# Last stage of a graph-network kernel: GpSimd scales every fourth tile, VectorE takes one tile of eight from ScalarE

## The chip, the cores and the metric

The kernel runs on one core of one Trainium2 chip. The metric is the device time of one execution in microseconds (us). A core has five engines with queues of their own: TensorE (PE, with PEld for its weight loads), VectorE (DVE), ScalarE (ACT), GpSimd (POOL) and SyncE (SP, which here only issues DMAs). They meet through semaphores: an instruction adds to one when it is done, and another queue waits until a count is reached. Everything queued behind a waiting instruction on the same engine waits too.

## The reference, cut to what matters

```python
# x [50000,128] f32; edge_attr [25000,128]; u and the weights are small
sums = segment_sum(edge_attr, src); v_e = sums / max(cnt, 1)
out = concat([x, v_e, u[batch]], axis=1)
for W, b, g, bt in three layers:
    out = bn(relu(out @ W.T + b), g, bt)      # bn: over all 50000 rows
y = x + out
return (y - mean(y)) / sqrt(var(y) + 1e-5)    # LayerNorm over the 128 features of a row
```

The last stage does the third layer's batch normalisation, the sum with x and the LayerNorm.

## The kernel before, in words

The 50000 rows are 98 tiles of 512 columns (`NH = 98`): on each of 128 partitions a tile holds 4 rows of 128 features (`HT = 4`); the last two tiles have 106 partitions. The output of layer 2 lies transposed in SBUF (`hcol(q)`). The last stage treats tile q, in slot s = q % 8, with one PSUM bank for each slot:

- SP (`load_x2`, L501) loads x of tile q+6 into `zcol`, and stores (`store`, L508) tile q-7, in one order: load, store, load, store. A load waits for the normalisation of tile q+1; a store waits in `applied` (L320) until its tile is finished.
- ACT normalises tile q+1 into one of two stage buffers (`normalise`, L786).
- PE (`total3`, L1298) adds x and transposes y back into PSUM bank s. First it waits in `applied` for tile q-8, whose bank it takes. For slots 3 and 7 (`dve_adds`) it only transposes, and DVE adds x into SBUF (`residual`, L1037).
- DVE takes the statistics of 4 rows (`ln_stats`, L1050).
- POOL works on a pair of tiles, 2k and 2k+1, in small operations of 128x8: `moments` (L602) turns the statistics into variances (L611 to L623). ACT takes the root (`ln_sqrt`, L792), DVE the reciprocal (`rstd`, L1057), and POOL multiplies the mean with it (`shift`, L625, its operation at L629). POOL's order is shift(k-1), moments(k), shift(k), moments(k+1), and so on (`pairs`, L631). Its first four pairs are written out, the rest stand in a loop of four pairs. All other engines have loops of eight tiles.
- `ln_apply` is the last scaling and shift, 4 instructions of 128x128 for a tile, one for each row group. Even tiles are ACT's, from PSUM (L798), six tiles after their number. Odd tiles are DVE's, four tiles after (L1062): slots 1 and 5 from PSUM, slots 3 and 7 from SBUF.

The order on DVE for tile q is: residual(q) if s is 3 or 7; the apply of tile q-4 if s is odd, or the reciprocal for tile q-4's pair if s is even; statistics of q. On ACT: the root for tile q-5's pair if s is odd; normalise q+1; the apply of tile q-6 if s is even.

Of the kernel before, what the change touches and what calls it, by code (L numbers as in the profile page):

```python
# [7 lines left out]
def gnn_resnorm_kernel(nc, x, src, edge_attr, u, W0, b0, W1, b1, W2, b2, g0, bt0, g1, bt1, g2, bt2, table, out):  # L8
# [23 lines left out]
    ALU = mybir.AluOpType  # L32
# [3 lines left out]
    N, D = x.shape  # L36
# [4 lines left out]
    NBF = N // BN  # L41
# [3 lines left out]
    HT = 4  # L45
# [15 lines left out]
    BEHIND = 7  # L61
    AHEAD = 6
    PART = 76
    BANKS = 8
    PER = 4
# [15 lines left out]
    o_full = out[0:NBF * BN, :].rearrange("(g p s i) f -> p s g (i f)", p=P, s=2, i=HT)  # L81
    o_last = out[NBF * BN:N, :].rearrange("(p s i) f -> p s (i f)", s=2, i=HT)
# [7 lines left out]
    with ctx:  # L90
# [3 lines left out]
        def sem(name):  # L94
            return ctx.enter_context(nc.semaphore(name))
# [27 lines left out]
        lnm = oneh[:, 1, P:P + 4 * 5 * 2 * HT].rearrange("p (a k i) -> p a k i", a=4, k=5)  # L123

        ps = ctx.enter_context(nc.psum_tensor("ps", [P, 8, 512], fp32))
# [3 lines left out]
        with sa:  # L129
# [73 lines left out]
        out_w = [sem(f"out_w{i}") for i in range(4)]  # L203
# [8 lines left out]
        posf_ok, late_ok, late_sum, dump_ok = sem("posf_ok"), sem("late_ok"), sem("late_sum"), sem("dump_ok")  # L212
        turn = sem("turn")
        act_turn = sem("act_turn")
        xT_done, xT_ready, mx_done, oh0_ready, mz_done, st0 = (
            sem("xT_done"), sem("xT_ready"), sem("mx_done"), sem("oh0_ready"), sem("mz_done"), sem("st0"))
        f_zero, f_in, f_got, f_done = sem("f_zero"), sem("f_in"), sem("f_got"), sem("f_done")
# [1 line left out]
            sem("f_T"), sem("f_Tc"), sem("f_P"), sem("f_Pc"), sem("f_keys"), sem("f_row"), sem("f_idx"), sem("f_C"),  # L219
            sem("f_sum"), sem("fch"))  # L220
        f_sameok = sem("f_sameok")
        lna_ready, lnv_ready = sem("lna_ready"), sem("lnv_ready")
        lnrs_ok, lnm1_ok, lnm2_ok, lnm3_ok = sem("lnrs_ok"), sem("lnm1_ok"), sem("lnm2_ok"), sem("lnm3_ok")
        eps_ok = sem("eps_ok")
        mm = [None, sem("mm1"), sem("mm2")]
# [5 lines left out]
        y_ready, sum_done, res_ready, lnst_ok, lnv_ok, lnsd_ok, lnr_ok = (  # L231
            sem("y_ready"), sem("sum_done"), sem("res_ready"), sem("lnst_ok"), sem("lnv_ok"), sem("lnsd_ok"),
            sem("lnr_ok"))
# [6 lines left out]
        def np_(q):  # L240
            return PL if isinstance(q, int) and q >= NHF else P
# [34 lines left out]
        def zcol(q):  # L276


            if isinstance(q, int):
                if q < AHEAD:  # L280
                    return xr[:, q, :] if q < PER else tabr[:, q - PER, 0:HC]
                return h[:, (q - AHEAD) * HC:(q - AHEAD + 1) * HC]
            return h[:, bass.ds((q - AHEAD) * HC, HC)]
# [28 lines left out]
        def dve_adds(s):  # L312

            return s % PER == 3

        def pair(q, s):

            return (q - s % 2) // 2

        def applied(eng, q):  # L320

            q, odd = q
            if not (isinstance(q, int) and q < 0):
                eng.wait_ge(lnv_ready if odd else lna_ready, (q - odd) // 2 + 1)

        def blocks(eng, step, peel=1):

# [44 lines left out]
        def _(sp):  # L372
# [123 lines left out]
            def rows_of(full, last, q, k):  # L496
                if isinstance(q, int):
                    return last[:, q % 2, :] if q >= NHF else full[:, q // NBF, q % NBF, :]
                return full[:, k, bass.ds(q - k * NBF, 1), :]
# [6 lines left out]
                sp.dma_start(zcol(q)[0:np_(q), :], rows_of(x_full, x_last, q, k)).then_inc(x2_in[s], 16)  # L506

            def store(q, s, k=None):  # L508
                applied(sp, (q, s % 2))
                sp.dma_start(rows_of(o_full, o_last, q, k), zcol(q)[0:np_(q), :]).then_inc(out_w[s], 16)  # L510

            sp.wait_ge(mz_done, NH)
            sp.wait_ge(add_done, NBF)
# [6 lines left out]
            def move(q, s, k=None):  # L520
                if not (isinstance(q, int) and q + AHEAD >= NH):
                    load_x2(q + AHEAD, (s + AHEAD) % BANKS, k)
                if not (isinstance(q, int) and q < BEHIND):
                    store(q - BEHIND, (s - BEHIND) % PER, k)

            for k in range(2):
                for q in range(k * NBF, k * NBF + 2 * BANKS):
# [6 lines left out]
            for q in range(NHF, NH + BEHIND):  # L534
                if q < NH:
                    move(q, q % BANKS)
                else:
                    store(q - BEHIND, (q - BEHIND) % PER)
            for s in range(PER):
                sp.wait_ge(out_w[s], 16 * len(range(s, NH, PER)))  # L540

# [2 lines left out]
        def _(pool):  # L544
# [4 lines left out]
            for b in range(EB):  # L549
                last = nc.gpsimd.memset(most[:, b * BI:(b + 1) * BI], LEVEL[b] - 0.5)  # L550
# [51 lines left out]
            def moments(k, r, last):  # L602
                pn = PL if last else P
                me, mo = lnst[0:pn, r % 2, :, 1], lnst[0:pn, r % 2, :, 4]
                ve, vo = lnst[0:pn, r % 2, :, 2], lnst[0:pn, r % 2, :, 5]
                nmean, v, d = (lnm[0:pn, r, i, :] for i in range(3))
                pool.wait_ge(lnst_ok, 2 * k + 2)
                applied(pool, (2 * k - BANKS, 0))
                applied(pool, (2 * k - BANKS + 1, 1))
                pool.sem_inc(turn, 1)  # L610
                nc.gpsimd.tensor_tensor(d, me, mo, ALU.subtract)  # L611
                nc.gpsimd.tensor_tensor(v, ve, vo, ALU.add)
                nc.gpsimd.tensor_tensor(nmean, me, mo, ALU.add).then_inc(lnm1_ok, 1)
                pool.wait_ge(lnm1_ok, k + 1)
                pool.sem_inc(turn, 1)
                nc.gpsimd.tensor_tensor(d, d, d, ALU.mult)
                nc.gpsimd.tensor_scalar(nmean, nmean, -0.5, None, ALU.mult).then_inc(lnm2_ok, 1)
                pool.wait_ge(lnm2_ok, k + 1)
                pool.sem_inc(turn, 1)
                nc.gpsimd.tensor_scalar(d, d, D / 4.0, None, ALU.mult).then_inc(lnm3_ok, 1)  # L620
                pool.wait_ge(lnm3_ok, k + 1)
                pool.sem_inc(turn, 1)
                nc.gpsimd.tensor_tensor(v, v, d, ALU.add).then_inc(lnv_ok, 1)  # L623

            def shift(k, r, last):  # L625
# [2 lines left out]
                pool.sem_inc(turn, 1)  # L628
                nc.gpsimd.tensor_tensor(lnm[0:pn, r, 4, :], lnm[0:pn, r, 0, :], lnm[0:pn, r, 3, :], ALU.mult).then_inc(lnr_ok, 1)  # L629

            def pairs(k, r):  # L631
                if not (isinstance(k, int) and k == 0):
                    shift(k - 1, (r - 1) % 4, False)
                moments(k, r, isinstance(k, int) and k == NBF)

            for k in range(4):
                pairs(k, k)
            with pool.Fori(1, NBF // 4) as it:
                for r in range(4):
                    pairs(it * 4 + r, r)  # L640
            pairs(NBF, NBF % 4)
            shift(NBF, NBF % 4, True)


        @block.scalar
        def _(act):
# [162 lines left out]
            def final(q, s):  # L809
                some = lambda k: not (isinstance(q, int) and (q < k or q - k >= NH))  # L810
                if s % 2 and some(5):
                    ln_sqrt(q - 5, (s - 5) % BANKS)
                if some(-1):
                    normalise(q + 1, (s + 1) % BANKS)
                if s % 2 == 0 and some(6):
                    ln_apply(q - 6, (s - 6) % BANKS)

            halves(act, final, peel=2, per=BANKS)
# [5 lines left out]
        def _(dve):  # L824
# [237 lines left out]
            def ln_apply(q, s):  # L1062
                dve.wait_ge(lnr_ok, pair(q, s) + 1)
                pn, r = np_(q), s // 2
                for j in range(HT):
                    c, i = slice(j * D, (j + 1) * D), s % 2 * HT + j
                    v = zcol(q)[0:pn, c]
                    last = nc.vector.tensor_scalar(v, v if dve_adds(s) else ps[0:pn, s, c], lnm[0:pn, r, 3, i:i + 1], lnm[0:pn, r, 4, i:i + 1], ALU.mult, ALU.add)  # L1068
                last.then_inc(lnv_ready, 1)

            def final(q, s):
                some = lambda k: not (isinstance(q, int) and (q < k or q - k >= NH))
                if dve_adds(s) and some(0):
                    residual(q, s)
                if some(0):
                    stats_may(q, s)
                if s % 2 and some(4):
                    ln_apply(q - 4, (s - 4) % BANKS)
                if s % 2 == 0 and some(4):
                    rstd(q - 4, (s - 4) % BANKS)  # L1080
                if some(0):
                    ln_stats(q, s)
# [7 lines left out]
        def _(pe):  # L1090
# [206 lines left out]

            def total3(q, s):  # L1298

                applied(pe, (q - BANKS, s % 2))  # L1300
                pn = np_(q)
                if not dve_adds(s):
                    x2_there(pe, q, s)
                    nc.tensor.matmul(ps[0:pn, s, :], ident[0:pn, 0:pn], zcol(q)[0:pn, :], start=True, stop=False,  # L1304
                                     skip_group_check=True)
                pe.wait_ge(y_ready, q + 1)
                for j in range(HT):
                    y, dst = stage[:, s % 2, j * pn:(j + 1) * pn], ps[0:pn, s, j * P:(j + 1) * P]
                    if dve_adds(s):
                        last = nc.tensor.transpose(dst, y, ident[:])  # L1310
                    else:
                        last = nc.tensor.matmul(dst, y, ident[:], start=False, stop=j == HT - 1, skip_group_check=True)  # L1312
                last.then_inc(sum_done, 1)
# [28 lines left out]
```

## Time and profile before

| | us |
|---|---|
| Median of 3 runs | 870.99 |
| Lowest and highest | 869.47 and 875.76 |
| The profiled execution | 872.11 |
| Its span | 870.2 |
| PE, DVE, ACT, POOL busy in the span | 775.0, 683.4, 517.3, 331.2 |

The profile records one execution. "Busy" counts an engine's running instructions; two instructions that overlap by a little are both counted with their full duration in "mean ns", so a group of four is best read from its start to the start of the next group. A number in square brackets on a row is the idle time before it, and whom the engine waited for.

### The profile page before, as it was taken

What the parts mean: (1) busy time and instruction counts of PE and PEld (TensorE: products, weight loads), DVE (VectorE), ACT (ScalarE), POOL (GpSimd) and SP (SyncE); (2) the same over time, 40 slices, a digit from 0 to 9 for tenths busy, and PEclk for the clock granted to TensorE, in tenths of its full rate; (3) what the DMA queues carried; (4) which work ended last, traced back from release to release, by engine and by line L of the source; (5) the groups of instructions that cost most, each with busy time, mean ns of one, the idle gap of its engine ahead of it and who ended that gap; (6) DMA issues with size and microseconds to landing.
All of it is one profiled execution on the core that took longest, in us unless ns stands there. A gap on an engine that the chain in (4) does not pass through costs nothing.

```text
span 870.2 us, 18870 instructions
## 1 busy us (share of the span) xinstructions
PE 775.0 (89%) x3988; PEld 518.0 (60%) x3988; DVE 683.4 (79%) x2327; ACT 517.3 (59%) x965; POOL 331.2 (38%) x669
## 2 busy tenths in 40 slices
PE   5698999998993499999999889998999899999990
PEld 3477888886872276677676544443444466666660
DVE  6586888886862288888888668886888699999993
ACT  2143545544551055555555457875788689999992
POOL 1377767776777232332232200000000045544541
PEclk9898999999996599999999899998999999999996
DMA  9998978884333366666666420000000179999972
GB/s 293 287 331 296 296 245 249 266 269 151 110 112 90 105 190 190 202 194 193 199 195 178 142 85 0 0 0 1 0 0 0 34 239 329 326 323 320 324 285 106
DMA packets 72699, 155.67 MB, mean 179 GB/s; under 512 B 11856, under 2 KB 12840, under 8 KB 72670
## 3 DMA queue, kind: packets, MB, share of 16 engines
q1 hardware_dynamic: 66398, 142.45, 52.0%
q0 software_dynamic: 6272, 12.91, 4.5%
q8 instruction: 9, 0.15, 0.1%
q14 instruction: 20, 0.16, 0.1%
HBM read 90.62 MB, written 64.69 MB: 178 GB/s over the span
## 4 chain that ended last, share of the span: by engine, by line
PE 41%; DVE 13%; DMA 5%; issue 3%; ACT 1%; POOL 1%; DVEq 1%; SPq 1%; POOLq 0%; ACTq 0%
PE ps L1289 20%; PE ps L1243 8%; DVE oneh L1054 6%; PE ps L1239 5%; DMA xr<-r_rows 3%; PE ps L1231 3%; DVE h L1068 3%; PE ps L1224 3%; DMA h<-in_x 1%; DVE h L1041 1%; PE ps L1312 1%; PE ps L1304 1%; DVE stats L978 1%; POOL edge_table L567 0%; DVE oneh L1060 0%
## 5 line engine op out<-in xcount | busy, mean ns | idle before, releaser
L567 POOL DMA_INDIRECT edge_table<-rows,posI x196 | 189.2, 965 | 96.1 <-issue 75.4
L978 DVE BATCH_NORM_STATS2 stats<-h (+1 forms) x288 | 197.0, 690 | 32.2 <-ACT h L778 31.1
L1289 PE MATMUL ps<-h,oneh 128*128 (+1 forms) x384 | 170.3, 606 | 5.8 <-DVE oneh L1022 5.8
L970 DVE SCALAR_TENSOR_TENSOR oneh<-lo_row,tabr,ps 128x128 f32<-128x128 f32 (+1 forms) x392 | 109.8, 343 | 63.3 <-PE ps L1243 41.1
L778 ACT ACTIVATE h<-ps,bias 128x512 f32 (+1 forms) x192 | 131.9, 687 | 41.7 <-PE ps L1289 34.9
L861 DVE CUSTOM_DVE_ANT_0 junk<-ohh,ps 128x392 bf16<-128x392 bf16 x196 | 109.7, 560 | 48.2 <-PE ps L1156 46.6
L1289 PEld LDWEIGHTS ps<-h,oneh 128*128 128x128 f32 x384 | 74.3, 195 | 98.2 <-issue 94.2
L596 POOL TENSOR_TENSOR h<-h,xr 128x512 f32 (+1 forms) x48 | 60.8, 1267 | 157.0 <-ACT xr L736 141.2
L1243 PEld LDWEIGHTS ps<-oneh,tabr 128*128 128x128 f32 x784 | 101.9, 196 | 25.0 <-issue 24.0
L1243 PE MATMUL ps<-oneh,tabr 128*128 128x128 f32 (+1 forms) x784 | 106.0, 279 | 0.0
L1312 PEld LDWEIGHTS ps<-ident,stage 128*128 128x128 f32 (+1 forms) x592 | 76.7, 193 | 44.4 <-ACT stage L789 25.4
L725 ACT ACTIVATE stage<-ps 128x512 f32<-128x512 f32 (+1 forms) x50 | 29.7, 594 | 122.6 <-PE ps L1224 122.6
L611 POOL TENSOR_TENSOR oneh<-oneh 128x8 f32<-128x8 f32 (+1 forms) x49 | 10.2, 208 | 198.1 <-DVE oneh L1054 191.4
L1312 PE MATMUL ps<-ident,stage 128*128 128x128 f32 (+1 forms) x592 | 81.2, 281 | 2.5 <-ACT stage L789 2.4
L1304 PE MATMUL ps<-h,ident 128*128 (+2 forms) x138 | 72.9, 610 | 8.8 <-ACT h L803 6.8
L789 ACT ACTIVATE stage<-h,bn_c,bn_a 128x512 f32 (+1 forms) x96 | 74.2, 803 | 6.5 <-PE ps L1312 5.7
L1156 PE MATMUL ps<-ohh,before 128*128 128x392 bf16 x196 | 66.7, 340 | 5.8 <-DVE ohl L856 5.8
L803 ACT ACTIVATE h<-ps,oneh 128x128 f32 (+2 forms) x184 | 68.1, 446 | 2.9 <-POOL oneh L629 2.9
L1054 DVE BATCH_NORM_STATS2 oneh<-ps 128x6 f32<-128x128 f32 (+1 forms) x296 | 63.2, 276 | 5.5 <-PE ps L1312 5.5
L855 DVE TENSOR_SCALAR ohh<-hi_row,hiF 128x392 bf16<-128x392 f16 x196 | 67.1, 343 | 0.3
L1159 PE MATMUL ps<-ohh,ohl 128*128 128x392 bf16 x196 | 66.6, 340 | 0.0
L1148 PE MATMUL ps<-ohh,notbefore 128*128 128x392 bf16 x196 | 66.3, 338 | 0.1
(149 smaller groups left out, 1173.7 us busy)
## 6 DMA issues: line engine op xcount, KB each, us to landing
xr<-in_x SPq DMA_DIRECT2D x100, 256.0 KB, 4.3
tabr<-edge_table SPq DMA_DIRECT2D x98, 258.0 KB, 2.9
h<-in_x SPq DMA_DIRECT2D x90, 256.0 KB, 4.2
out<-h SPq DMA_DIRECT2D x90, 256.0 KB, 4.4
edge_table<-zero SPq DMA_DIRECT2D x28, 790.1 KB, 11.3
er<-in_edge_attr SPq DMA_DIRECT2D x24, 512.0 KB, 6.5
edge_table<-zero SPq DMA_DIRECT2D x2, 1580.2 KB, 12.0
edge_table<-rows,posI POOLq DMA_INDIRECT x196
```

The source lines that it names most:

```text
L567: pool.indirect_dma_start(out=table[:, :], out_offset=bass.IndirectOffsetOnAxis(ap=posI[0:tp(t), t:t + 1], axis=0), in_=rows[0:tp(t), b % ...
L778: nc.scalar.activation(hcol(q), ps[:, s, 0:HT * pn], ACT.Relu, bias=bias[:, l:l + 1]).then_inc(hr[l], 1)
L789: nc.scalar.activation(stage[:, s % 2, 0:HT * pn], hcol(q), ACT.Identity, bias=bn_c[:, 2:3], scale=bn_a[:, 2:3]).then_inc(y_ready, 1)
L803: last = nc.scalar.activation(zcol(q)[0:pn, c], ps[0:pn, s, c], ACT.Identity, bias=lnm[0:pn, r, 4, i:i + 1], scale=lnm[0:pn, r, 3, i:i + 1])
L861: nc.vector.tensor_tensor_reduce(out=junk[0:p, i % 2, :], in0=ohh[0:p, i % 4, :], in1=ps[0:p, i % 2, 0:NT], scale=1.0, scalar=0.0, op0=ALU ...
L970: last = nc.vector.scalar_tensor_tensor(out=oneh[:, s % 2, c], in0=lo1_row[:, 0:pn], scalar=tabr[:, s, j * RW + D:(j + 1) * RW], in1=ps[:, ...
L978: nc.vector.bn_stats(dst, hcol(q)).then_inc(stl[l], 1)
L1054: last = nc.vector.bn_stats(lnst[0:pn, s // 2 % 2, s % 2 * HT + j, :], z[0:pn, j * D:(j + 1) * D])
L1243: last = nc.tensor.matmul(ps[:, 4 + s, j * pn:(j + 1) * pn], tabr[:, s, j * RW:j * RW + D], oneh[:, s % 2, j * P:j * P + pn], start=not x_ ...
L1289: nc.tensor.matmul(ps[:, s, 0:HT * pn], WS, hcol(q), start=True, stop=True).then_inc(mm[l], 1)
L1304: nc.tensor.matmul(ps[0:pn, s, :], ident[0:pn, 0:pn], zcol(q)[0:pn, :], start=True, stop=False, skip_group_check=True)
L1312: last = nc.tensor.matmul(dst, y, ident[:], start=False, stop=j == HT - 1, skip_group_check=True)
```

## The change

The apply of slots 3 and 7 goes from DVE to POOL, which does it in SBUF, in place, with a semaphore of its own (`lnp_ready`). The apply of slot 6 goes from ACT to DVE, from PSUM, at s == 3 and five tiles after its number. So of eight tiles ACT applies 0, 2, 4, DVE 1, 5, 6, and POOL 3, 7. `applied` asks the semaphore of the tile's engine. POOL's loop is gone: all 49 pairs are written out.

```diff
+        def applier(s):
+            return {0: (lna_ready, 3, 1), 2: (lna_ready, 3, 2), 4: (lna_ready, 3, 3),
+                    1: (lnv_ready, 3, 1), 5: (lnv_ready, 3, 2), 6: (lnv_ready, 3, 3),
+                    3: (lnp_ready, 2, 1), 7: (lnp_ready, 2, 2)}[s]
+        def applied(eng, q, s):
             if not (isinstance(q, int) and q < 0):
-                eng.wait_ge(lnv_ready if odd else lna_ready, (q - odd) // 2 + 1)
+                done, each, nth = applier(s)
+                eng.wait_ge(done, (q - s) // BANKS * each + nth)
...
+            def ln_apply(k, r):                       # POOL
+                pool.wait_ge(lnr_ok, k + 1)
+                pool.sem_inc(turn, 1)
+                q = 2 * k + 1
+                for j in range(HT):
+                    v, i = zcol(q)[:, j * D:(j + 1) * D], HT + j
+                    last = nc.gpsimd.tensor_scalar(v, v, lnm[:, r, 3, i:i + 1], lnm[:, r, 4, i:i + 1], ALU.mult, ALU.add)
+                last.then_inc(lnp_ready, 1)
             def pairs(k, r):
                 if not (isinstance(k, int) and k == 0):
                     shift(k - 1, (r - 1) % 4, False)
                 moments(k, r, isinstance(k, int) and k == NBF)
+                if not (isinstance(k, int) and k == 0) and r % 2 == 0:
+                    ln_apply(k - 1, (r - 1) % 4)
-            for k in range(4):
-                pairs(k, k)
-            with pool.Fori(1, NBF // 4) as it:
-                for r in range(4):
-                    pairs(it * 4 + r, r)
-            pairs(NBF, NBF % 4)
+            for k in range(NBF + 1):
+                pairs(k, k % 4)
...
-                if s % 2 == 0 and some(6):
+                if s in (0, 2, 6) and some(6):        # ACT
                     ln_apply(q - 6, (s - 6) % BANKS)
...
-                if s % 2 and some(4):                 # DVE
+                if s in (1, 5) and some(4):
                     ln_apply(q - 4, (s - 4) % BANKS)
+                if s == 3 and some(5):
+                    ln_apply(q - 5, (s - 5) % BANKS)
+                if s == 7 and not isinstance(q, int):
+                    dve.sem_inc(dve_turn, 1)
...
-                applied(pe, (q - BANKS, s % 2))
+                applied(pe, q - BANKS, s)
```

## Rows read from the trace of the kernel before

**Rows 1.** Windows of the last stage: engines' busy us, PEclk, DMA share, GB/s.
```profile
702.00:727.85 25.85, 24.64 (x139) 17.07 (x138) 25.11 (x109) 24.99 (x57) 11.90 (x60) 1.00 0.89 295
753.70:779.55 25.85, 24.43 (x138) 16.80 (x137) 25.45 (x109) 25.13 (x57) 12.94 (x65) 1.00 0.96 329
```
**Rows 2.** Timeline of DVE, eight tiles: start, us, line, instructions, [idle before].
```profile
769.65 0.67 DVE L1041 TENSOR_TENSOR h<-ps,h 128x512 f32 x1
770.36 1.11 DVE L1068 TENSOR_SCALAR h<-h,oneh  x4
771.39 0.86 DVE L1054 BATCH_NORM_STATS2 oneh<-h 128x6 f32 x4
772.17 0.18 DVE L1060 RECIPROCAL oneh<-oneh 128x8 f32<-128x8 f32 x1
...
773.03 1.35 DVE L1068 TENSOR_SCALAR h<-ps,oneh 128x128 f32 x4
774.30 0.88 DVE L1054 BATCH_NORM_STATS2 oneh<-ps 128x6 f32<-128x128 f32 x4
775.17 0.20 DVE L1060 RECIPROCAL oneh<-oneh 128x8 f32<-128x8 f32 x1
...
778.70 0.18 DVE L1060 RECIPROCAL oneh<-oneh 128x8 f32<-128x8 f32 x1
...
782.57 0.67 DVE L1041 TENSOR_TENSOR h<-ps,h 128x512 f32 x1
```
**Rows 3.** Timeline of all engines in the loop: one POOL pair and its chain.
```profile
774.60 0.20 POOL L623 TENSOR_TENSOR oneh<-oneh 128x8 f32<-128x8 f32 x1 [0.18 <-POOL oneh L620]
774.84 0.30 ACT L795 ACTIVATE oneh<-oneh,eps 128x8 f32<-128x8 f32 x1
775.55 0.20 POOL L629 TENSOR_TENSOR oneh<-oneh 128x8 f32<-128x8 f32 x1 [0.75 <-DVE oneh L1060]
775.91 0.21 POOL L611 TENSOR_TENSOR oneh<-oneh 128x8 f32<-128x8 f32 x1 [0.15 <-issue]
776.88 1.11 DVE L1068 TENSOR_SCALAR h<-h,oneh  x4 [0.17 <-DVE h L1041]
777.21 0.31 POOL L620 TENSOR_SCALAR oneh<-oneh 128x8 f32<-128x8 f32 x1 [0.19 <-POOL oneh L617]
```
**Rows 4.** Timeline of POOL in its written-out pairs, ahead of its loop.
```profile
707.97 0.20 POOL L629 TENSOR_TENSOR oneh<-oneh 128x8 f32<-128x8 f32 x1 [1.26 <-DVE oneh L1060]
708.13 0.21 POOL L611 TENSOR_TENSOR oneh<-oneh 128x8 f32<-128x8 f32 x1
...
709.85 0.20 POOL L623 TENSOR_TENSOR oneh<-oneh 128x8 f32<-128x8 f32 x1 [0.18 <-POOL oneh L620]
```
**Rows 5.** Groups of POOL's instructions, whole span: count, busy us, mean ns.
```profile
L596 POOL TENSOR_TENSOR h<-h,xr 128x512 f32 x44 | 55.7, 1266 | 127.8 <-ACT xr L736 127.8
L617 POOL TENSOR_SCALAR oneh<-oneh 128x8 f32<-128x8 f32 x48 | 11.1, 232 | 0.1
L611 POOL TENSOR_TENSOR oneh<-oneh 128x8 f32<-128x8 f32 x48 | 10.0, 208 | 198.1 <-DVE oneh L1054 191.4 <-issue 1.9
L546 POOL IOTA iot<- 128x392 int32 x1 | 0.5, 451 | 0.0
L548 POOL IOTA dump_i<- 128x196 int32 x1 | 0.3, 288 | 0.0
```
**Rows 6.** Timeline of the stage's end, all engines.
```profile
838.02 0.29 SPq L506 DMA_DIRECT2D h<-in_x  x1
849.42 1.08 PE L1304 MATMUL ps<-h,ident 106*106 106x512 f32 x2 [1.33 <-DMA h<-in_x]
856.07 0.20 POOL L623 TENSOR_TENSOR oneh<-oneh 106x8 f32<-106x8 f32 x1 [0.18 <-POOL oneh L620]
857.02 0.20 POOL L629 TENSOR_TENSOR oneh<-oneh 106x8 f32<-106x8 f32 x1 [0.75 <-DVE oneh L1060]
857.25 1.50 ACT L803 ACTIVATE h<-ps,oneh 106x128 f32<-106x128 f32 x4 [0.65 <-POOL oneh L629]
```

More of the change, by code:

```diff
@@ L214, in gnn_resnorm_kernel @@
         act_turn = sem("act_turn")
+        dve_turn = sem("dve_turn")
         xT_done, xT_ready, mx_done, oh0_ready, mz_done, st0 = (
@@ L221, in gnn_resnorm_kernel @@
         f_sameok = sem("f_sameok")
-        lna_ready, lnv_ready = sem("lna_ready"), sem("lnv_ready")
+        lna_ready, lnv_ready, lnp_ready = sem("lna_ready"), sem("lnv_ready"), sem("lnp_ready")
         lnrs_ok, lnm1_ok, lnm2_ok, lnm3_ok = sem("lnrs_ok"), sem("lnm1_ok"), sem("lnm2_ok"), sem("lnm3_ok")
@@ L318, in pair @@
             return (q - s % 2) // 2
-        def applied(eng, q):
-            q, odd = q
+        def applier(s):
[3 more added lines that the diff above has]
+        def applied(eng, q, s):
             if not (isinstance(q, int) and q < 0):
-                eng.wait_ge(lnv_ready if odd else lna_ready, (q - odd) // 2 + 1)
+                done, each, nth = applier(s)
+                eng.wait_ge(done, (q - s) // BANKS * each + nth)
         def blocks(eng, step, peel=1):
@@ L508, in store @@
             def store(q, s, k=None):
-                applied(sp, (q, s % 2))
-                sp.dma_start(rows_of(o_full, o_last, q, k), zcol(q)[0:np_(q), :]).then_inc(out_w[s], 16)
+                applied(sp, q, s)
+                sp.dma_start(rows_of(o_full, o_last, q, k), zcol(q)[0:np_(q), :]).then_inc(out_w[s % PER], 16)
             sp.wait_ge(mz_done, NH)
@@ L523, in move @@
                 if not (isinstance(q, int) and q < BEHIND):
-                    store(q - BEHIND, (s - BEHIND) % PER, k)
+                    store(q - BEHIND, (s - BEHIND) % BANKS, k)
             for k in range(2):
@@ L537, in _ @@
                 else:
-                    store(q - BEHIND, (q - BEHIND) % PER)
+                    store(q - BEHIND, (q - BEHIND) % BANKS)
             for s in range(PER):
@@ L607, in moments @@
                 pool.wait_ge(lnst_ok, 2 * k + 2)
-                applied(pool, (2 * k - BANKS, 0))
-                applied(pool, (2 * k - BANKS + 1, 1))
+                applied(pool, 2 * k - BANKS, 2 * r)
+                applied(pool, 2 * k - BANKS + 1, 2 * r + 1)
                 pool.sem_inc(turn, 1)
@@ L1067, in ln_apply @@
                     v = zcol(q)[0:pn, c]
-                    last = nc.vector.tensor_scalar(v, v if dve_adds(s) else ps[0:pn, s, c], lnm[0:pn, r, 3, i:i + 1], lnm[0:pn, r, 4, i:i + 1], ALU.mult, ALU.add)
+                    last = nc.vector.tensor_scalar(v, ps[0:pn, s, c], lnm[0:pn, r, 3, i:i + 1], lnm[0:pn, r, 4, i:i + 1], ALU.mult, ALU.add)
                 last.then_inc(lnv_ready, 1)
```

## The prediction

> **What bounds the kernel now.** The change touches only the last stage, so I read the windows of that stage first, then the timelines of its engines in the loop, then the groups of POOL. In a window of 25.85 us DVE is busy for 25.45, ACT for 25.13, PE for 24.43, and the DMA engines for 96% at 329 GB/s; POOL alone has room, with 12.94 us, and the granted clock is 1.00 [rows 1]. With four resources this full, the timeline must say which one sets the pace. On DVE every group starts as the one before ends: from one residual at 769.65 to the second after it at 782.57, eight tiles take 12.92 us [rows 2]. DVE sets the pace.
>
> POOL's idle time is deceptive. Its work is a ring: the variances leave it (L623, ends 774.80), ACT's root starts at 774.84, DVE's reciprocal at 775.17, and POOL goes on with L629 at 775.55 [rows 2, 3]. So 0.37 us from L623's end to the reciprocal and 0.38 from there to L629: 0.75 us is the least the ring takes outside POOL, and one wait in two is already that short. POOL cannot begin the moments of the next pair before it has done the shift of this one. Anything put behind the moments competes with this ring, not with an idle engine.
>
> **The change part by part, for eight tiles.** DVE loses two SBUF applies, 770.36 to 771.39 and the like, 1.03 us each by their starts. It gains one PSUM apply, 773.03 to 774.30, 1.27 us, and the statistics behind a PSUM apply take 0.87 where those behind an SBUF apply take 0.78 [rows 2]. Net: -2.06 + 1.27 + 0.09 = -0.70, so DVE needs 12.92 - 0.70 = 12.22 us. It is uneven, though. From one reciprocal to the next DVE now takes 3.00 us (772.17 to 775.17) or 3.53 (775.17 to 778.70, with a residual); the four of a loop come to 12.92, so the other one with a residual is about 3.4 [rows 2]. After the change they are 3.0, 2.4 (slots 6, 7: no apply), 3.0 and 3.8 (slots 2, 3: residual and the new PSUM apply).
>
> ACT loses four instructions of 0.45 us of its 12.6 busy, PE does what it did, and the two wait less for a bank. PE is busy 24.43 of 25.85, at most 12.2 of 12.92 us [rows 1]. All this lies under DVE's or POOL's time and is costed at nothing; without that cover PE could not pass 12.2 us, about DVE's own new bound. SP issues the same DMAs in the same order. Its store of a POOL tile waits for POOL and holds the load behind it, but that store comes seven tiles after its number, and POOL ends its apply less than five after, so I cost it at nothing. If that cover goes, a late load stalls PE, as one does for 1.33 us at the stage's end [rows 6].
>
> POOL's loop is gone. In the loop L611 starts 0.36 us after L629, written out 0.16, and from L629's start to L623's end a written-out pair takes 2.08 us [rows 3, 4]. I use 2.08; that is 0.2 us saved per pair. The added cost is one apply of four TENSOR_SCALAR of 128x128 in every second pair. The trace has no such shape. Bounds from POOL's rows: a TENSOR_SCALAR of 8 columns takes 232 ns; a second input and output stream costs (1266 - 208)/504 = 2.10 ns per column (L596 against L611), a stream that is only written (451 - 288)/196 = 0.83 ns (the two IOTAs) [rows 5]. One input and one output lie between: 232 + 120 x 0.83 = 332 ns and 232 + 120 x 2.10 = 484 ns, middle 408. The two scalars now come from SBUF instead of the instruction, which no row prices: at nothing 408, at most a few tens of ns by what 8 columns of a second input do (they don't show: 208 against 232). I take 450 ns, and keep 332 and, for the unpriced scalars, 550 as the ends. Neighbours on POOL overlap by some 0.04 us (708.13 is 0.16 after 707.97, whose duration is 0.20) [rows 4], so an apply holds POOL for A = 4 x 0.45 - 0.17 = 1.63 us (1.16 to 2.03).
>
> There is a gain in it which the durations show: while DVE's SBUF apply runs from 776.88, POOL's L620 takes 0.31 us instead of 0.23 [rows 3]. Such applies are gone after the change, so I let POOL's new instructions run undisturbed. The Trainium skill (SBUF — State Buffer, section Who interferes with whom) says that a VectorE operation in a two-port mode, as tensor_scalar in SBUF may enter, blocks GpSimd for its whole length, while one with at most one SBUF input outside these modes does not. By that rule, the trace's 0.31 us agrees, and the sum stays undisturbed too.
>
> **The sum.** Call the reciprocal of slots 6 and 7 time 0. DVE's 3.8 us make the next one at 3.8, and its 3.0 us the one after at 6.8; POOL's first apply fits in that stretch as long as A is below 1.9. Then 0.38 to L629, 2.08 of shift and moments, A, 2.08 again, 0.37 to the reciprocal: 6.8 + 0.38 + 2.08 + A + 2.08 + 0.37 = 11.71 + A. With A = 1.63 that is 13.34 us for eight tiles, 0.42 over the 12.92 of now, though DVE would need but 12.22. DVE waits for POOL at the reciprocal of slots 6 and 7. Above A = 1.9 both applies bind: 2 x (2.08 + A + 2.08 + 0.75) = 9.82 + 2A.
>
> From 706 us, where the loop's pace begins, to the last load at 838.02 [rows 6] there are 132/12.92 = 10.2 groups of eight: +4.3 us. Behind that load the end is a fixed chain (11.4 us until PE uses it, then the last tiles and stores), with one thing added: the apply of tile 95 stands between the last L623, which ends at 856.27, and the last L629, 0.75 later [rows 6]. It lengthens that gap to A, +0.9. Total +5.2 us. The profiled execution took 872.11, a span of 870.2 and 1.9 around it, and is 1.1 over the median; 870.99 + 5.2 = 876.2, which I give as 876.
>
> The Trainium skill (GPSIMD Engine Reference, section 3.1) prices a well-made GpSimd loop at about 1.8 cycles per element at 1.2 GHz and keeps elementwise work on VectorE as the rule. An estimate from that page for 120 more columns is 0.18 us, an instruction of 0.41 us, A = 1.48 and +3.5 us in all; no run here shows it yet.
>
> **The rivals.** (a) POOL's apply is cheap enough to vanish in the ring's wait, and DVE paces alone: 12.22 us, -0.70 x 10.2 = -7.1, 864. For it: POOL is idle half of the time. Against: even 332 ns give 11.71 + 1.16 = 12.87, which is 870; it takes under 250 ns for each instruction.
> (b) Slower by over 1%: the scalars from SBUF make an instruction dear. At 550 ns A is 2.03, both applies bind, 9.82 + 4.06 = 13.88, +0.96 x 10.2 + 1.3 = +11, 882. It decides from about 520 ns. For it: nothing in the trace has SBUF scalars on POOL. Against: the slope it needs is at or over that of two inputs, 2.10 ns. It ends on the other side of the bound, as one mechanism. At 600 ns it would be 9.82 + 4.46 = 14.28, 886.
> (c) The DMA engines, at 96% [rows 1], cap any gain: then a cheap POOL apply gives about 871, not 864. Against: this only matters where (a) holds, and 4 more per cent would still be 12.4 us.
> (d) The change does nothing measurable, as POOL's price is 332 to 370 ns and its wait just eats DVE's gain: 870 to 873. This is the low end of my own case.
>
> **How the numbers follow.** About 1%, 8.7 us, is what a measurement of this kernel can tell from no change. My case with (d), POOL pacing at 332 to 520 ns, 870 to 879: 0.56. (a): 0.09, two thirds of it within 1%, as 864 is only 0.8% below. (b): 0.30. (c): 0.05, within 1%. Beyond 1% faster remains 0.05 with unforeseen help to ACT and PE; so faster 0.05, same 0.64, slower 0.31. The range of 8 in 10 runs from 866, between (a) and my low end, to 886, (b) at 600 ns; my case alone is 870 to 879.
>
> **What the profile would show.** A POOL TENSOR_SCALAR of 128x128 at 0.33 to 0.52 us, 96 of them; L629 directly behind them in every second pair, with no wait, and 0.75 us of wait in the others; DVE idle at its reciprocal for ACT's root, about 1 us in eight tiles; no POOL operation of 0.31 us any more; ACT with over 1 us of idle in eight tiles. I am wrong if DVE shows no idle time (then (a)), if POOL's instruction is over 0.52 us (then (b)), or if stores or PE wait for POOL's apply, which I costed at nothing.

## The result, and the profile after

| | before | after |
|---|---|---|
| Median of 17 runs, us | 870.9 | 878.2 |
| Lowest and highest | 865.2 and 876.5 | 870.5 and 882.0 |
| The profiled execution | 872.11 | 870.49 |

The ratio is 1.0086, 95% interval 1.0061 to 1.0112: by this ratio the changed kernel is 7.5 us slower (5.3 to 9.8). The forecast was 876, the range 866 to 886, and within 1% the likeliest. The profiled execution after happens to be the fastest of its 17, because the stages ahead of the last one were quicker in it: bn_c, which opens the last stage, is ready at 682.1 us instead of 690.3. So the two traces must be compared inside the last stage. From bn_c to the end it takes 179.9 us before and 186.5 after. In the trace of before the stage also opens at a lower granted clock, 0.77 for its first 7.4 us against 1.00 after. From the third tile's statistics on, behind that, it is 172.45 against 180.73 us: 8.3 us longer.

POOL's groups in the last stage of the changed kernel (busy us, mean ns, idle before). The first is the new one; nothing like it stood in [rows 5]:

```profile
L644 POOL TENSOR_SCALAR h<-h,oneh 128x128 f32<-128x128 f32 x92 | 40.0, 448 | 0.3 <-issue 0.3
L627 POOL TENSOR_SCALAR oneh<-oneh 128x8 f32<-128x8 f32 x47 | 10.9, 231 | 9.0 <-POOL oneh L624 9.0
```

448 ns, where the forecast had 450. L627 is the L620 of before: its longest was 318 ns there ([rows 3] has one of 0.31) and is 233 ns now, with a mean of 231.

The timeline of POOL after, in the loop of the other engines (L630 is the L623 of before, L636 the L629, L644 the apply):

```profile
769.67 0.20 POOL L636 TENSOR_TENSOR oneh<-oneh 128x8 f32<-128x8 f32 x1 [0.82 <-DVE oneh L1074]
...
771.61 0.20 POOL L630 TENSOR_TENSOR oneh<-oneh 128x8 f32<-128x8 f32 x1 [0.18 <-POOL oneh L627]
771.80 1.74 POOL L644 TENSOR_SCALAR h<-h,oneh 128x128 f32<-128x128 f32 x4
773.51 0.20 POOL L636 TENSOR_TENSOR oneh<-oneh 128x8 f32<-128x8 f32 x1
...
776.53 0.20 POOL L636 TENSOR_TENSOR oneh<-oneh 128x8 f32<-128x8 f32 x1 [0.93 <-DVE oneh L1074]
...
780.37 0.20 POOL L636 TENSOR_TENSOR oneh<-oneh 128x8 f32<-128x8 f32 x1
...
782.25 0.20 POOL L630 TENSOR_TENSOR oneh<-oneh 128x8 f32<-128x8 f32 x1 [0.18 <-POOL oneh L627]
```

From shift to shift it is 3.84 us with an apply between and 3.02 without. 3.84 is pure POOL work: 2.14 to the end of L630, and 1.70 from there to the next shift, in which the four applies run without a gap. Only every second shift still waits for DVE's reciprocal, against every one before.

The timeline of DVE after, to be set beside [rows 2]:

```profile
769.30 0.18 DVE L1074 RECIPROCAL oneh<-oneh 128x8 f32<-128x8 f32 x1
...
770.16 0.67 DVE L1055 TENSOR_TENSOR h<-ps,h 128x512 f32 x1
...
773.06 0.19 DVE L1074 RECIPROCAL oneh<-oneh 128x8 f32<-128x8 f32 x1
...
774.08 1.37 DVE L1082 TENSOR_SCALAR h<-ps,oneh 128x128 f32 x4
...
776.17 0.18 DVE L1074 RECIPROCAL oneh<-oneh 128x8 f32<-128x8 f32 x1
...
777.03 0.67 DVE L1055 TENSOR_TENSOR h<-ps,h 128x512 f32 x1
...
779.04 0.20 DVE L1074 RECIPROCAL oneh<-oneh 128x8 f32<-128x8 f32 x1 [0.30 <-ACT oneh L809]
779.16 0.84 DVE L1068 BATCH_NORM_STATS2 oneh<-ps 128x6 f32<-128x128 f32 x4
780.84 1.37 DVE L1082 TENSOR_SCALAR h<-ps,oneh 128x128 f32 x4 [0.84 <-POOL oneh L636]
782.12 0.88 DVE L1068 BATCH_NORM_STATS2 oneh<-ps 128x6 f32<-128x128 f32 x4
782.92 0.18 DVE L1074 RECIPROCAL oneh<-oneh 128x8 f32<-128x8 f32 x1
...
783.78 0.67 DVE L1055 TENSOR_TENSOR h<-ps,h 128x512 f32 x1
```

From 770.16 to the second residual after it, at 783.78, eight tiles take 13.62 us instead of 12.92. DVE, which before waited for no other engine in the loop, now has two waits: 0.30 us for ACT's root at the reciprocal (forecast, but at about 1 us), and 0.84 us in front of its own apply, until POOL's delayed shift is there (not forecast). The view of who waited for whom, from 715 to 835 us of the changed kernel (total us, times, longest):

```profile
ACT oneh L809 <- POOL oneh L630: 16.5, 27, 1.3
POOL oneh L636 <- DVE oneh L1074: 16.2, 18, 1.2
PE ps L1322 <- ACT h L817: 10.0, 17, 0.8
DVE h L1082 <- POOL oneh L636: 7.0, 8, 1.1
DVE oneh L1074 <- ACT oneh L809: 2.8, 9, 0.4
```

The window that answers to [rows 1], after:

```profile
753.70:779.55 25.85, 23.44 (x131) 15.90 (x130) 23.57 (x99) 21.66 (x47) 17.81 (x76) 1.00 0.91 310
```

DVE is busy 23.57 us instead of 25.45, ACT 21.66 instead of 25.13, POOL 17.81 instead of 12.94, the DMA engines 91% instead of 96%. No engine is full any more, as one would expect where a ring of waits sets the pace.

### The profile page after: what moved, and what is told of

Its sections match the earlier page's. It is cut to its first block, busy times and chain, and to the rows that moved or that the text cites. A ratio compares the mean times of both kernels' runs of the same rounds, so it can differ in the third digit from the quotient of the medians.

```text
span 868.6 us, 18755 instructions
## 1 busy us (share of the span) xinstructions
PE 768.3 (88%) x3988; PEld 512.8 (59%) x3988; DVE 675.0 (78%) x2279; ACT 503.5 (58%) x917; POOL 368.3 (42%) x765
## 4 chain that ended last, share of the span: by engine, by line
PE 43%; DVE 9%; POOL 5%; issue 4%; DMA 3%; ACT 1%; DVEq 1%; SPq 0%; POOLq 0%; ACTq 0%
PE ps L1307 20%; PE ps L1261 9%; PE ps L1257 5%; DVE oneh L1068 3%; PE ps L1249 3%; PE ps L1242 3%; DVE h L1082 2%; DMA xr<-r_rows 2%; PE ps L1330 2%; POOL h L644 2%; PE ps L1322 1%; DVE stats L992 1%; ACT stage L803 1%; DVE h L1055 1%; DMA xr<-in_x 0%
## 5 line engine op out<-in xcount | busy, mean ns | idle before, releaser
L618 POOL TENSOR_TENSOR oneh<-oneh 128x8 f32<-128x8 f32 (+1 forms) x49 | 10.2, 208 | 188.8 <-DVE oneh L1068 188.3
L686 ACT ACTIVATE rows<-ps 128x512 f32<-128x512 f32 x48 | 28.7, 597 | 62.0 <-PE ps L1142 62.0
```

## Experiments

Below, "a period" is the time of eight tiles, read in the timeline of DVE from one residual to the second after it, from a stretch in which it repeats. Where a ratio has an interval, both kernels ran on one chip; the kernel before had medians from 872.4 to 874.1 us there, so the medians below are to be set against those and not against 870.9. Each trace gives the period far more sharply than the times do.

**1. The loop written out, alone**

```diff
-            with pool.Fori(1, NBF // 4) as it:
-                for r in range(4):
-                    pairs(it * 4 + r, r)
+            for k in range(NBF + 1):
+                pairs(k, k % 4)
```

> The kernel before, with POOL's loop over pairs written out and nothing else changed. Both theories: DVE paces, 12.92 us for eight tiles, as before, so the time is that of before within 1 us (870 to 872). What the writing out does show is that POOL's stretch from L629 to the end of L623 falls from 2.27 to 2.08 us, and its waits for the reciprocal grow by as much. If fetching the longer code cost something, POOL would show idle time put down to issue and the time would be over 873.

The timeline of DVE:

```profile
757.09 0.88 DVE L1050 BATCH_NORM_STATS2 oneh<-ps 128x6 f32<-128x128 f32 x4
757.89 0.18 DVE L1056 RECIPROCAL oneh<-oneh 128x8 f32<-128x8 f32 x1
...
758.75 0.67 DVE L1037 TENSOR_TENSOR h<-ps,h 128x512 f32 x1
...
771.48 0.67 DVE L1037 TENSOR_TENSOR h<-ps,h 128x512 f32 x1
```

The ratio is 0.9989 (0.9953 to 1.0025), but the period is 12.73 us, 0.19 below before. Writing out POOL's loop gives something by itself, though in the loop alone: the end of the stage gives it back (see 11). In [rows 2] the reciprocal at 775.17 starts 0.03 us after ACT's root ends ([rows 3], 774.84 + 0.30), and it takes 0.20 us where the one at 778.70 takes 0.18. DVE had no gap that the view calls idle, yet every second reciprocal was just being waited for. So "DVE sets the pace" was true only to 0.19 us. The 0.87 us which the prediction read for the statistics behind a PSUM apply held such a wait; here it is 0.80 (757.09 to 757.89).

**2 to 4. None, two or three of POOL's four instructions**

```diff
-                for j in range(HT):
+                for j in range(HT // 2):     # three: range(3); none: only the semaphore is raised
                     last = nc.gpsimd.tensor_scalar(v, v, ...)
```

> The changed kernel without POOL's four apply instructions: the tiles of slots 3 and 7 are left without their last scaling and shift, and only the semaphore is raised. Theory R (the ring through POOL paces the changed kernel, because the apply stands in front of the next shift): eight tiles fall from 13.62 to DVE's own 12.2 us, 0.7 below the kernel before; time 863 to 865. Rival D (the uneven DVE, with residual and PSUM apply at slot 3, costs the time, not POOL's work): eight tiles stay at 13.4 to 13.6, time 876 to 878. Rival C (PE or the DMA engines cap the stage where it was): 12.9 us, 871.

> The changed kernel with two of POOL's four apply instructions for each tile of slots 3 and 7: half the rows of these tiles are left without the last scaling and shift. Theory R: two take 0.85 us, hardly more than the 0.75 us that the ring needs outside POOL anyway, so nearly nothing is added: eight tiles in 12.2 to 12.5 us, time 864 to 867. A rival by which every instruction on POOL costs its share (a port it shares, a queue): half of what four cost, 12.9 us, 871.

> The changed kernel with three of POOL's four apply instructions: a quarter of the rows of slots 3 and 7 is left without the last scaling and shift. Three hold POOL for 1.27 us. Theory R: both applies then give 13.62 - 2 x 0.43 = 12.76 us for eight tiles, below the 12.86 at which the kernel runs with none or two, so 12.86 to 12.95: the step comes with the fourth. If each instruction cost its share from two on: 12.86 + 0.38 = 13.24.

| POOL's instructions for each tile | period, us | ratio to before |
|---|---|---|
| none | 12.86 | 0.9983 (0.9947 to 1.0018) |
| two | 12.86 | 0.9970 (0.9933 to 1.0007) |
| three | 13.12 | one execution, 874.9 us |
| four (the change) | 13.62 | 1.0086 (1.0061 to 1.0112) |

The first two cost nothing, the third 0.26 us, the fourth 0.50. That is the ring theory's shape: what lies under a wait is free, what outlasts it is paid. But the theory's number for three (12.86 to 12.95) was missed, and 13.12 is nearer to the 13.24 of equal shares. It had taken both applies of a period to bind. Without POOL's instructions the two waits in question are 0.75 us (in front of the shift at 758.00) and 1.61 (at 764.93). The timeline of POOL with three, which hold it for 1.27 us:

```profile
761.20 0.20 POOL L636 TENSOR_TENSOR oneh<-oneh 128x8 f32<-128x8 f32 x1
...
767.89 0.20 POOL L636 TENSOR_TENSOR oneh<-oneh 128x8 f32<-128x8 f32 x1 [0.32 <-DVE oneh L1074]
```

Behind tile 3's apply the shift has no wait left, behind tile 7's it still waits 0.32. So the third instruction is paid for once a period, and only the fourth brings the second apply, too, to its bound. For none, the number of the ring theory and that of its first rival were wrong (12.2 and 13.4 to 13.6); the 12.9 of the rival by which PE or the DMA engines cap the stage came nearest. Without POOL's work DVE does not get its 12.2 us. The timeline of DVE without POOL's instructions, with one operation each of POOL and ACT:

```profile
754.74 0.18 DVE L1071 RECIPROCAL oneh<-oneh 128x8 f32<-128x8 f32 x1
...
757.61 0.20 DVE L1071 RECIPROCAL oneh<-oneh 128x8 f32<-128x8 f32 x1 [0.31 <-ACT oneh L806]
...
759.95 0.20 POOL L630 TENSOR_TENSOR oneh<-oneh 128x8 f32<-128x8 f32 x1 [0.18 <-POOL oneh L627]
760.45 0.30 ACT L806 ACTIVATE oneh<-oneh,eps 128x8 f32<-128x8 f32 x1
760.78 0.20 DVE L1071 RECIPROCAL oneh<-oneh 128x8 f32<-128x8 f32 x1
...
764.56 0.18 DVE L1071 RECIPROCAL oneh<-oneh 128x8 f32<-128x8 f32 x1
...
767.59 0.18 DVE L1071 RECIPROCAL oneh<-oneh 128x8 f32<-128x8 f32 x1
```

The four intervals are 2.87, 3.17, 3.78 and 3.03. In the first, with no apply, DVE would need but 2.44, and waits for the ring, which cannot do a pair under 2.08 + 0.75 = 2.83. The time that DVE saves there can't be carried into the interval of 3.78, which holds the residual and the new apply. The 3.17 has another cause: POOL's variances are ready at 760.15, but ACT, in the middle of its own apply, starts the root only at 760.45, and the reciprocal at 760.78 waits for it.

**5. POOL takes its tiles, but ACT keeps slot 6**

```diff
-                if s in (0, 2, 6) and some(6):            # ACT
+                if s % 2 == 0 and some(6):
...
-                if s == 3 and some(5):                    # DVE
-                    ln_apply(q - 5, (s - 5) % BANKS)
```

> One part of the change alone: POOL takes slots 3 and 7, but ACT keeps slot 6, so DVE applies only slots 1 and 5 and has 10.9 us of work for eight tiles. Theory R: the ring needs 2 x (2.14 + 1.70 + 2.08 + 0.75) = 13.3 us whatever DVE has to do, so eight tiles take 13.3 to 13.6 us and the time is 875 to 878, though DVE is lighter by two us. Rival D: DVE's new apply was the trouble; without it the next bound is ACT with 12.6 us, time 867 to 869.

The ratio is 1.0044 (1.0009 to 1.0078), median 875.6, and the period 13.50. DVE is relieved of 1.3 us in each period and the period falls by 0.12. From bn_c to the end the stage takes 186.5 us in both traces. The heavier DVE is not what made the change slow.

**6. The apply ahead of the moments**

```diff
                 shift(k - 1, (r - 1) % 4, False)
+                if not (isinstance(k, int) and k == 0) and r % 2 == 0:
+                    ln_apply(k - 1, (r - 1) % 4)
                 moments(k, r, isinstance(k, int) and k == NBF)
```

> The changed kernel with POOL's apply moved ahead of the next pair's moments, behind the shift: the same instructions, only the place is another. Theory R: the apply no longer covers the wait for the ring, so each pair of pairs takes 2.14 + 1.70 + 0.83 longer path: shift, apply, moments, wait, shift, moments, wait = 2 x 2.11 + 1.70 + 2 x 0.80 = 7.5 us, 15.0 for eight tiles against 13.6, time about 890. A rival by which only POOL's total work or a shared port counts: 13.6, 877.

The time of the one execution is 912.4 us, the period 15.7 to 15.9. (The theory gave 890; this execution also came to bn_c only at 695.8 us, the profiled one of before at 690.3.) POOL's total work is the same, and so is the port that it uses; only the place in the ring differs, and that costs another 2.2 us a period. It is more than the 15.0 expected: the apply now waits 0.22 us for its own shift, and this is in the ring too: from the shift at 774.45 to the one at 779.27 it takes 4.82. The timeline of POOL with the apply ahead:

```profile
774.45 0.20 POOL L636 TENSOR_TENSOR oneh<-oneh 128x8 f32<-128x8 f32 x1 [0.88 <-DVE oneh L1074]
774.87 1.75 POOL L644 TENSOR_SCALAR h<-h,oneh 128x128 f32<-128x128 f32 x4 [0.22 <-POOL oneh L636]
...
778.32 0.20 POOL L630 TENSOR_TENSOR oneh<-oneh 128x8 f32<-128x8 f32 x1 [0.18 <-POOL oneh L627]
779.27 0.20 POOL L636 TENSOR_TENSOR oneh<-oneh 128x8 f32<-128x8 f32 x1 [0.75 <-DVE oneh L1074]
```

Every shift waits again, 0.75 to 0.88 us, with nothing to fill the wait.

**7 and 8. The apply cut in two, and its control**

```diff
-    BEHIND = 7
+    BEHIND = 9                                            # both kernels
...
-                applied(pe, q - BANKS, s)                 # PE, both kernels
+                if not dve_adds(s):
+                    applied(pe, q - BANKS, s)
+                elif not (isinstance(q, int) and q < BANKS):
+                    pe.wait_ge(res_ready, (q - BANKS - 3) // PER + 1)
...
-                if not (isinstance(k, int) and k == 0) and r % 2 == 0:
-                    ln_apply(k - 1, (r - 1) % 4)          # POOL, the split kernel only
+                if r % 2 == 0 and k > 0:
+                    ln_apply(k - 1, (r - 1) % 4, 0)       # rows 0 and 1
+                if r % 2 and k > 2:
+                    ln_apply(k - 2, (r - 2) % 4, 1)       # rows 2 and 3, a pair later
...
```

> Control for the split kernels: the changed kernel, POOL's apply in one piece, but with PE taking the bank of slots 3 and 7 after DVE's residual, and stores nine tiles after their number. Theory R: nobody was waiting for POOL's apply there, so eight tiles stay at 13.6 us. If the early bank or the late store had made the gain of the split kernels, it would show here: 12.9 us.

> The changed kernel with POOL's apply cut in two: two instructions behind the moments of the next pair, two behind those of the pair after. Each half holds POOL for 0.85 us, about the 0.75 to 0.95 us of its wait. So that nobody waits for the later half, PE takes the bank of slots 3 and 7 when DVE's residual has read it, and stores come nine tiles after their number instead of seven. Theory R (what costs is that the apply outlasts the ring's wait): eight tiles fall from 13.62 to the 12.86 us of the kernels with none or two of the instructions, time 869 to 871. A rival by which POOL's total work counts: no change from 13.6, time 877.

The control's period is 13.62, as the change's own, and from the third tile's statistics to the end it takes 180.70 us against 180.73: nobody had been waiting for POOL's apply, neither PE for the bank nor SP for the store. With the split the period is 12.87, the ratio 1.0002 (0.9972 to 1.0032):

```profile
776.76 0.67 DVE L1059 TENSOR_TENSOR h<-ps,h 128x512 f32 x1
...
789.63 0.67 DVE L1059 TENSOR_TENSOR h<-ps,h 128x512 f32 x1
```

The same 96 instructions on POOL cost nothing in the loop once each half is about as long as the wait it lies under.

**9 and 10. Two versions built on it**

One gives POOL slot 3 alone, cut in two, and leaves slot 7 on DVE and slot 6 on ACT. The other gives POOL slots 3 and 7, both cut in two, and leaves slot 6 on ACT (the edits of 5 and of 7 and 8 together).

> Only slot 3 goes to POOL, cut in two as in the split kernel with its early bank and late stores; DVE keeps slots 1, 5 and 7, ACT all even ones. DVE needs 12.74 - 1.03 = 11.7 us, the ring's halves vanish in its waits. Theory R with ACT and PE as the next bound (ACT busy 25.27 of 25.85 us with the loop written out, so 12.4 to 12.5 for eight tiles): 12.4 to 12.6, time 866 to 869, below both kernels. If the hand-over of banks between ACT and PE already binds at 12.7 to 12.9, as it seems to where POOL has no apply at all, the time is that of before, 870 to 872.

> Slots 3 and 7 go to POOL, each cut in two, ACT keeps all even slots, DVE has only slots 1 and 5 and 10.8 us of work for eight tiles. Theory R with ACT as the next bound: 12.4 to 12.6 us for eight tiles, time 866 to 869. If PE's and ACT's hand-over binds: 12.7 to 12.9, time 870 to 872. If POOL's total work counts: as with ACT keeping its slot and the apply in one piece, 13.5, time 876.

Their ratios are 0.9962 (0.9928 to 0.9996) and 0.9935 (0.9901 to 0.9969), medians 869.2 and 868.8 where the kernel before had 874.1, the period 12.62 in both. By the runs the second beats the kernel before by 5.7 us (2.7 to 8.6); it was not run beside the changed one. In a window of its loop:

```profile
753.70:779.55 25.85, 24.41 (x144) 17.70 (x143) 22.47 (x96) 25.02 (x58) 19.98 (x83) 1.00 0.97 336
```

Two quite different loads of DVE end at one period, so something else had become the bound. How little of the 5.7 us the trace accounts for stands at the end of 11.

**11. What holds the stage then**

```diff
-                if s == 3 and some(5):
-                    ln_apply(q - 5, (s - 5) % BANKS)
+                if s == 3 and some(5):
+                    dve.wait_ge(lnr_ok, pair(q - 5, 6) + 1)
+                    dve.sem_inc(lnv_ready, 1)
```

(with POOL's instructions gone as in 2)

> The changed kernel without any apply of slots 3, 7 and 6 (these three tiles of eight are left without the last scaling and shift; POOL and DVE only raise the semaphores). It asks what held eight tiles at 12.86 us when POOL's apply was gone. Theory U (DVE is uneven: 3.8 us between two reciprocals, then less than 2.83 in the pair without an apply, which the ring cannot use): with the apply of slot 6 gone the intervals are 3.0 and 2.83, 11.7 us, and PE with 11.7 us of work and its waits makes it 11.9 to 12.2; time 861 to 864. Rival C (the DMA engines, at 0.96 busy, hold the stage): 12.8, 870.

The ratio is 0.9992 (0.9952 to 1.0032) and the period 12.61: above what the theory of the uneven DVE gave, below what the DMA rival gave, and equal to that of 9 and 10, though both DVE and POOL are lighter. The slower period of 2, 12.86, goes when the apply of slot 6 goes, so the uneven DVE has a part in it. By which path is not shown: in 2 the chain that ended last, from 754 to 768 us, has mostly lines of ACT and PE too, and none of DVE. The floor at 12.61 is another. The timeline of PE:

```profile
756.07 1.12 PE L1320 MATMUL ps<-h,ident 128*128 x2 [0.40 <-ACT h L814]
757.03 1.05 PE L1328 MATMUL ps<-ident,stage 128*128 128x128 f32 x8
757.92 1.02 PE L1320 MATMUL ps<-h,ident 128*128 x2
758.78 1.05 PE L1328 MATMUL ps<-ident,stage 128*128 128x128 f32 x8
...
762.33 1.12 PE L1320 MATMUL ps<-h,ident 128*128 x2 [0.30 <-ACT h L814]
```

and of ACT in the same stretch:

```profile
759.98 0.81 ACT L800 ACTIVATE stage<-h,bn_c,bn_a 128x512 f32 x1 [0.28 <-PE ps L1328]
760.70 1.48 ACT L814 ACTIVATE h<-ps,oneh 128x128 f32 x4
762.07 0.30 ACT L806 ACTIVATE oneh<-oneh,eps 128x8 f32<-128x8 f32 x1
```

This is a second ring, between PE and ACT: PE takes a bank and does two tiles (756.07 to about 759.8), then ACT may normalise into a stage buffer (759.98), behind it ACT applies an even tile (760.70), and only then has PE its next bank (762.33). It is 6.26 us for four tiles, then 6.35, 12.61 in all. The view called the chain that ended last, taken for this stretch, gives PE's and ACT's lines alone. In the loop that ring, and not the DMA engines, is the floor: they moved 336 GB/s in 10 against 329 before, though their busy share read 0.97 and 0.96. What is not shown is how far the DMA engines would let the loop go without it.

**What the end of the stage takes back.** The period is not the stage. From the third tile's statistics to the end it takes 172.45 us before, 172.60 in 1, 171.93 in 9, 171.70 in 10 and 171.06 in 11. In 10 the loop (its first to its 22nd residual) is 3.6 us shorter than before, and what follows is 2.9 longer. The x of the last tile comes 11.7 us after its load was issued, no sooner than before (11.4), so the shorter the loop, the longer PE waits: 1.33 us before [rows 6], 1.70 in 1, 2.12 in 10, 2.62 in 11. The end in 10, by the timeline of PE and a window:

```profile
842.84 2.01 PE L1327 MATMUL ps<-h,ident 106*106 106x512 f32 x2 [2.12 <-DMA h<-in_x]
842.84:846.37 3.53, 3.53 (x10) 2.22 (x10) 0.15 (x1) 1.62 (x5) 2.04 (x9) 0.54 0.27 104
```

PE's work on that tile takes 3.53 us at a granted clock of 0.54, near the lower of its two levels, 1.2 GHz; before it took 1.95 at 1.00 (849.42 to 851.37). So of the 5.7 us that the runs give for 10 the last stage shows 0.75 in its trace. The profiled execution of 10 reached bn_c at 685.7 us, that of before at 690.3, in stages which the change doesn't touch; where the rest of the 5.7 comes from is not shown.

## Why the prediction was right, and where it was not

- **POOL's instruction.** Estimated at 450 ns between 332 and 484 plus the unpriced scalars; it takes 448. Four of them hold POOL for 1.70 us, not 1.63, as they overlap by less than small ones do. Right, with 0.07 us missing.
- **The estimate from the Trainium skill** (GPSIMD Engine Reference, section 3.1) of 0.41 us was 0.04 below the measured 448 ns.
- **The port.** POOL's operations of 0.31 us are gone, and POOL's applies have nearly the same length throughout (442 to 449 ns). In 9, where DVE keeps the apply of slot 7 in SBUF, single operations of 128x8 take up to 0.33 again. The Trainium skill's rule of the shared port (SBUF — State Buffer, section Who interferes with whom) agrees with these three.
- **The ring through POOL paces.** Right, and shown: adding instructions costs nothing up to two (2 to 4), moving them ahead costs 2.2 us a period (6), cutting them in two takes all of the loop's cost away (7), relieving DVE does not (5).
- **The step that was mis-sized: the sum 11.71 + A**, 13.34 forecast, 13.62 measured. It let the first apply "fit" in DVE's 3.8 + 3.0 us as long as A was below 1.9. The trace shows both applies binding at A = 1.70. What it left out, priced at nothing without a reason, is DVE's own wait for the shift: DVE's PSUM apply of slots 1 and 5 needs it, POOL's apply delays it, and DVE sat 0.84 us in front of it. The measured period is 3.84 + 3.02 + 3.84 + 2.92, POOL's stretch twice and, between, DVE's way from shift over apply, statistics and reciprocal back to shift. With A = 1.70 the old sum gives 13.41. Of the other 0.21, 0.06 is POOL's stretch, 2.14 and not 2.08 where its shift had to wait. The rest is DVE's wait: its two intervals take 6.87 (769.30 to 776.17) and not 6.8, and the last way to the reciprocal takes 0.47 (782.45 to 782.92) and not 0.37, with 0.02 back elsewhere.
- **Groups of eight and the end.** 0.70 x 10.2 = 7.1 us for the period; some periods were 13.9, which brings the mean to 13.67 (nine from 708.68 to 831.75). In one of them POOL's apply begins 0.26 us late with nothing awaited (792.54); why is not shown. The end took what was forecast, 0.9: the last apply now stands in front of the last shift, which comes 1.69 us after the end of the last L630 instead of 0.75 [rows 6]. Together 8.0 to 8.6 us; the stage measured 8.3, the runs 7.5.
- **DVE's own 12.22 us, rival (a).** Wrong as a floor. It added four intervals and let the short one of 2.4 lend its time to the long one, but the ring's least is 2.83, and ACT's root came late in another. Even 12.6 was not reached (12.86 in 2). So the change never had 0.70 us a period to gain, but 0.06.
- **"Costed at nothing".** SP's store and PE's bank for slots 3 and 7: right, the control of 7 moved nothing. ACT's and PE's share at nothing was right in the sum, but its reason was not: PE was not far from being the bound through its banks, and that is where 9 to 11 end.
- **Rival (c), the DMA engines.** Not in the loop at these rates: 10 ran at 12.62 us and 336 GB/s. But over the whole stage something like it holds, as the last load comes no sooner after its issue and the end takes back most of what the loop saves (11). **Rival (d)** asked for an instruction of 332 to 370 ns and falls with 448.
- **The chances.** The cases add up to 0.67 within 1% and 0.30 slower, the line with the sum says 0.64 and 0.31.

The traces make up the loss as follows, 8.1 us in all against the 7.5 of the runs. POOL's applies cost 0.76 us a period (13.62 against 12.86), or 7.8, and 0.9 at the end. The rest of the change gains 0.06 a period, or 0.6: the written-out loop gives 0.19 by itself, and the new shares of ACT and DVE lose 0.13 of it again (12.86 against 12.73).

## What to carry to other kernels

An engine that is idle half of the time may be idle inside a ring; what it can take for nothing in one place is the length of the wait there, not the sum of its idle time. Ask of each added instruction what stands behind it on its engine and who waits for that, and cut the work into pieces as long as the waits. When an engine is relieved, look at each interval between its hand-overs, not at the sum: time saved in one is lost where a ring's least time exceeds it. And read the whole stage, not only the period: here the end took back most of what the faster loops saved.

## What the runs showed of the hardware

- A TENSOR_SCALAR of 128x128 on POOL with both scalars from SBUF takes 448 ns (442 to 449 in the changed kernel), against 232 for 128x8 with the scalar in the instruction. Four in a row start 0.43 us apart; the small ones overlap by 0.04.
- The way from one engine to another differs: POOL to ACT 0.04 us (774.60 + 0.20 to 774.84), ACT to DVE 0.03, DVE to POOL 0.18 ([rows 2] and [rows 3]); from POOL's shift to DVE's apply 0.27 to 0.37 (780.37 + 0.20 to 780.84, and 773.51 + 0.20 to 774.08, after).
- An engine can be held by a wait without any idle time in the view. In 1 DVE's period fell by 0.19 us when POOL's loop went, though DVE's row showed no gap in the stretch before.
- In 10 PE stood idle for 2.12 us ahead of its last tile, and the granted clock of the 3.53 us behind was 0.54; before it stood idle for 1.33, and the clock stayed at 1.00.
